# Both projections behind the first burst of a head pair, and the bilinear keys as two 64-column products

## The chip, the core and the metric

The kernel runs as one program on one core of a Trainium2 chip. The metric is the time of the device in microseconds (us). Three runs of the kernel before gave 3535.55 us as median (3535.48 to 3536.8). A profiled execution of its own gives every row shown below.

## The reference, cut to what matters

A transformer block in float32 on x of 8 batches x 1024 rows x 256 columns: attention with 16 heads of 64, added to x, then a feed-forward network. Only the attention is touched.

```
xn = norm(norm(x)) * gamma
q, k, v = heads(xn @ Wq), heads(xn @ Wkv)          # 16 heads of 64
q = rotary(q) * 64 ** -0.5 ; k = rotary(k)
kt = einsum('bhnd,hde->bhne', k, W_bilinear)        # the bilinear keys
attn = softmax(einsum('bhid,bhjd->bhij', q, kt)) ; out = (attn @ v) @ Wo
```

## The kernel before, in words

**Tiles.** Two heads (e = 0, 1) are a pair: 128 partitions, 64 for each head. 8 batches x 8 pairs make 64 pairs. The function `span(k, t, b)` exists once for each engine and is the program of one step, number t (k is the same counted so that its parity and its place in the batch are known). `pairs` runs t from -2 to 63. In step t the attention of pair t is computed (`attn`, t from 0), the row maxima of the scores of pair t + 1 (`prep`, t from -1 to 62), and the projections of pair t + 2 (`proj`, t to 61). The feed-forward network follows as a phase of its own.

**A step has four quarters** (q = 0 to 3). TensorE (PE) begins each with a *burst*: for each head 4 tiles of the scores of pair t, in parts high x high, low x high, high x low (and, for two of the four, the negated maxima as a fourth product, L790), woven with 4 products for the maxima of pair t + 1 (L829). The two heads use 64 rows of the array each. Then comes a middle part with products over the whole array, and then the products of probabilities and values (L971, "PV"), 64 columns of the array for each head. The middle parts are:
- quarter 0: key projection (L901) in two halves, to the banks "shared" (M) and X[0], and then `sums` (L841), four products of 32 columns that add the probabilities' partial sums, to M
- quarter 1: query projection (L901) in two halves, then the turn of the negated maxima of half 0 (`turn_max`, L834)
- quarter 2: value projection (L920), and the turn of a normed tile of x (L927)
- quarter 3: the bilinear keys (L944), one float32 product of 128 columns for each half (two instructions in the trace), then the turn of the maxima of half 1

**The order of the work** is written out by hand. Each engine works strictly in its program's order, and a wait holds all that stands behind it. The bursts' maxima products use three banks in turn, X[0], X[1], M (`bank_of`), so the 4th product of a burst waits for VectorE's (DVE) reduction of the 1st (`x_red`, L799).

**DVE**: in each quarter 8 reductions `row_max` (L711). Then in quarter 0 `rotate(t, K)` (L699, L701: two products with cosine and sine for each half) and `norm_z` (L607); in quarter 1 the low part of the queries `q_lo` (L721, `QL`, 128x1024 out of SBUF) for the pair projected in the step before, `rotate(t, Q)` and a small offset; in quarter 2 `x_low` and a small reciprocal; in quarter 3 the low parts of the keys (L747, one for each half, each after ScalarE's `k_hi`), then `statistics` of a tile of x (L628 to L633).

**ScalarE (ACT)**: 8 exponentials in each quarter (L538). Between them it seeds score banks with the negated maxima (`seed`, L509, four copies for a quarter; before quarters 0 and 1 with half 0, before 2 and 3 with half 1) and copies results out: in quarter 3 `k_hi` (L567, two), the turned maxima (L515), and `q_hi` (L578), which waits for the rotated queries and for the end of the burst.

**GpSimd (POOL)**: 14 additions of probabilities for a pair (L459), and one `rope` addition (L465) for the keys and one for the queries.

**SyncE's queue (SP)**, in order, in a step: swap of the keys' rotated rows (L316, 4 DMAs), `store_z`, swap of the queries, `sum_columns`, `max_rows(t, 0)` (L321, L324), load of x and, in every second step, of weights (L286), store of the tile; in every eighth step instead the load of a whole batch's x, `load_xt` (L306) and L408; then `max_seeds(t, 0)` (L332, 512 KB broadcast of the maxima to all partitions, after L324 has landed), `max_rows(t, 1)`, `store_inverse`, `max_seeds(t, 1)`, `load_inverse`.

The rotation keeps its sine product in one array for keys and queries, so `rotate(t, Q)` waits, before its sine product of a half, until the swap DMAs of the keys' half have landed (L700).

Of the kernel before, what the change touches and what calls it, by code (L numbers as in the profile page):

```python
# [179 lines left out]
def attention(nc, x, xt_scr, w_scr, z_scr, inv_scr, nm_scr, w_out, late, late_in, stage, XT, W, V, WB, prob, space, ident, gam, alpha, ffn_in, ffn_parts, next_loads):  # L180
    with ExitStack() as ctx:
# [91 lines left out]

        def cols(c):
            return slice(c * HALF, (c + 1) * HALF)

        @blk.sync
        def _(sp):
# [82 lines left out]
            def span(k, t, b):  # L361
                attn, prep, proj = has(k)
                if proj:
                    for c in two:
                        swap(K, t, c)
                if k >= 2:
                    for h in two:
                        store_z(k - 2, t - 2, h)
                if k == T - 2:
# [13 lines left out]
                if proj:  # L383
                    for c in two:
                        swap(Q, t, c)
# [96 lines left out]
        def _(act):  # L482
# [12 lines left out]
            def copy_sums(t):  # L495
                wait(act, l_made, 4 * t + 4)
                wait(act, l_in, 16 * t)
                nc.scalar.activation(sum_rows[:, :], M[:, :], ACT.Copy).then_inc(l_copied, 1)
# [12 lines left out]
            def max_row(t, h):  # L511
# [3 lines left out]
                nc.scalar.activation(nmt[32 * h:32 * h + 8, :], X[1][32 * h:32 * h + 8, 0:P], ACT.Copy).then_inc(nm_hi, 1)  # L515

            def span(k, t, b):
# [4 lines left out]
                for q in range(QUADS):  # L522
# [8 lines left out]
                    for jj in range(4):  # L531
                        n = 4 * q + jj
                        for e in (1, 0):
                            if attn:
# [3 lines left out]
                                nc.scalar.activation(prob[:, n % RING, e, :], S[e][n % 2][:, :], ACT.Exp).then_inc(exped[e], 1)  # L538
                    if proj and q == 2:
                        for c in two:  # L540
# [6 lines left out]
                                                 src.rearrange("p (a n) -> p a n", a=2), ACT.Copy).then_inc(v_copied, 1)  # L547
                    if q == 2 and has_tile(k):
# [14 lines left out]
                    if q == 3:  # L563
                        def keys(c):
                            wait(act, kt_made, 2 * (t + 2) + c + 1)
# [4 lines left out]
                        if prep:  # L570
                            max_row(t, 1)
# [14 lines left out]
        def _(dve):  # L586
# [116 lines left out]
            def span(k, t, b):  # L703
                attn, prep, proj = has(k)
                u = k % 2
                for q in range(QUADS):
# [11 lines left out]
                    if q == 1:  # L718
                        if prep:
                            wait(dve, hi_made[Q], t + 2)  # L720
                            nc.vector.tensor_tensor(QL[1 - u][:, :], rot[Q][:, :], QH[1 - u][:, :], ALU.subtract)\  # L721
                                .then_inc(lo_made[Q], 1)
                        if proj:
                            rotate(t, Q)
# [17 lines left out]
                    if q == 3:  # L742
                        if proj:
                            for c in two:
# [13 lines left out]
        def _(pe):  # L758
# [34 lines left out]
            def max_score(k, t, v, q, jj, e):  # L793
# [10 lines left out]
                elif q == 0 and i == 1:  # L804
                    wait(pe, nm_hi, 2 * (t + 1))
                elif q and i == 1:
                    wait(pe, x_red[1], 16 * (t + 1) + 4 * q)
                    if q == 2:
                        wait(pe, nm_hi, 2 * (t + 1) + 1)
                    if q == 3 and has_tile(k):  # L810
                        wait(pe, x_lo, 2 * (t + 3))
                elif q and not proj:
                    wait(pe, x_red[1], 16 * (t + 1) + 4 * q - (1 if i == 0 else 2))
                    if q == 1 and i == 2:
                        wait(pe, l_copied, t)
                elif q and i == 0:
                    if q < 3:
                        wait(pe, sin_made[q - 1], 2 * pp + 2)
                    else:
                        wait(pe, v_copied, 2 * pp + 2)  # L820
                elif q == 1:
                    wait(pe, sin_made[K], 2 * pp + 1)
# [575 lines left out]
```

## Time and profile before

| | us |
|---|---|
| median of three runs | 3535.55 |
| profiled execution, its own time | 3532.18 |
| its span, first to last instruction | 3530.2 |
| PE busy / DVE / POOL / ACT | 3433.8 / 2690.6 / 2619.9 / 2309.4 |
| one step in mid-kernel, four quarters | 45.13 (12.25, 11.23, 11.53, 10.12) |
| swap DMA, issue to landing (median) | 2.0 |
| seed DMA (512 KB), issue to landing: median, longest | 4.0, 10.9 |

How to read it: a busy share is an average over all stages. A timeline row is "start, length, engine, line, instruction, number of instructions merged", with the idle time in front and what ended it in brackets. Matmuls overlap, so distances between starts tell their rate, and their lengths don't.

### The profile page before, as it was taken

How to read it: one execution, taken by the hardware profiler on the slowest of the kernel's cores; microseconds unless marked ns; L12 is line 12 of the kernel's file. 1: busy time of each engine (PE TensorE's matmuls, PEld its weight loads, DVE VectorE, ACT ScalarE, POOL GpSimd, SP SyncE). 2: the span in 40 equal slices, each digit the busy share in tenths (PEclk: the TensorE clock that was granted, in tenths of full speed). 3: DMA queues.
4: the chain of work that ended last, by engine and by line, in shares of the span. 5: the costliest groups of instructions: out<-in, count | busy, mean ns of one | idle time of the engine just before them, and what ended most of it. 6: DMA issues, size and time to landing. Idle time of an engine off the chain costs nothing. (4 is left out here: it accounts for less than half of the span.)

```text
span 3530.2 us, 71270 instructions
## 1 busy us (share of the span) xinstructions
PE 3433.8 (97%) x21150; PEld 2213.1 (63%) x21150; DVE 2690.6 (76%) x4441; ACT 2309.4 (65%) x4402; POOL 2619.9 (74%) x1279
## 2 busy tenths in 40 slices
PE   6999999999999999999999999999999996999999
PEld 4655555555555555555555555566666663888888
DVE  6677777777777767777777777777777776899998
ACT  2666666767666767766666666667666674555555
POOL 2888888888888888888888888888888893222222
PEclk8999999999999999999999999999999998999999
DMA  5223332233333232332233333233322232333332
GB/s 199 81 93 117 100 98 91 93 113 100 99 98 117 100 101 94 115 100 99 94 116 100 100 100 112 100 100 100 118 91 90 71 111 71 92 97 98 98 97 68
DMA packets 255232, 355.81 MB, mean 101 GB/s; under 512 B 40236, under 2 KB 163628, under 8 KB 250412
## 3 DMA queue, kind: packets, MB, share of 16 engines
q1 hardware_dynamic: 245676, 343.35, 29.5%
q10 hardware_dynamic: 9216, 8.39, 0.7%
q8 instruction: 156, 2.56, 0.3%
q14 instruction: 184, 1.51, 0.1%
HBM read 219.55 MB, written 62.12 MB: 80 GB/s over the span
## 5 line engine op out<-in xcount | busy, mean ns | idle before, releaser
L459 POOL TENSOR_TENSOR prob_sum<-prob_sum,prob 128x1024 f32<-128x1024 f32 x762 | 1874.6, 2460 | 292.9 <-ACT prob L538 242.9
L538 ACT ACTIVATE prob<-scores 128x512 f32<-128x512 f32 x2048 | 1072.9, 600 | 377.7 <-PE scores L783 365.8
L711 DVE TENSOR_REDUCE row_max<-max_scores 128x1 f32<-128x512 f32 x1536 | 987.2, 683 | 429.9 <-PE max_scores L829 413.7
L971 PE MATMUL attn_out<-prob,v 128*64 128x512 f32 x4096 | 935.3, 598 | 0.0
L774 PE MATMUL scores<-q_hi,k_hi 64*128 64x512 f32 x2048 | 776.8, 416 | 10.4 <-ACT scores L509 6.6
L783 PE MATMUL scores<-q_lo,k_hi 64*128 64x512 f32 x2048 | 750.2, 395 | 0.0
L779 PE MATMUL scores<-q_hi,k_lo 64*128 64x512 f32 x2048 | 747.5, 394 | 1.8 <-issue 1.8
L971 PEld LDWEIGHTS attn_out<-prob,v 128*64 128x64 f32 x4096 | 271.3, 136 | 548.4 <-issue 546.7
L829 PE MATMUL max_scores<-k_hi,q_hi 64*128 64x512 f32 x1536 | 575.7, 427 | 6.5 <-DVE rows L701 2.7
L509 ACT ACTIVATE scores<-neg_max_seeds 128x512 f32<-128x512 f32 x1024 | 553.4, 603 | 11.6 <-DMA neg_max_seeds<-neg_max_halves 11.6
L774 PEld LDWEIGHTS scores<-q_hi,k_hi 64*128 64x128 f32 x2048 | 376.6, 185 | 282.6 <-issue 158.7
L790 PE MATMUL scores<-neg_max,ones_rows 64*128 64x512 f32 x1024 | 399.3, 392 | 0.0
L783 PEld LDWEIGHTS scores<-q_lo,k_hi 64*128 64x128 f32 x2048 | 374.4, 185 | 25.4
L459 POOL TENSOR_TENSOR prob_sum<-prob 128x1024 f32<-128x1024 f32 x127 | 304.7, 2399 | 102.7 <-ACT prob L538 102.7
L779 PEld LDWEIGHTS scores<-q_hi,k_lo 64*128 64x128 f32 x2048 | 358.2, 185 | 17.5
L1104 POOL TENSOR_TENSOR up_scale<-veps_b,halfpow 128x1 f32<-128x1 f32 x64 | 35.1, 549 | 426.7 <-DVE up_biased L1233 402.5
L711 DVE TENSOR_REDUCE row_max<-shared 128x1 f32<-128x512 f32 x512 | 347.6, 679 | 0.0
L465 POOL TENSOR_TENSOR rows<-rows 128x1024 f32<-128x1024 f32 x128 | 304.6, 2380 | 27.9 <-DMA rows<-rows 27.9
L829 PEld LDWEIGHTS max_scores<-k_hi,q_hi 64*128 64x128 f32 x1536 | 264.8, 185 | 51.6 <-DVE row_max L711 20.4
L901 PE MATMUL shared<-xt_batch,w_group 128*128 128x512 f32 x768 | 217.1, 419 | 10.7 <-issue 7.7
L829 PE MATMUL shared<-k_hi,q_hi 64*128 64x512 f32 x512 | 201.6, 394 | 0.3
L790 PEld LDWEIGHTS scores<-neg_max,ones_rows 64*128 64x128 f32 x1024 | 188.9, 184 | 16.5
(146 smaller groups left out, 4881.4 us busy)
## 6 DMA issues: line engine op xcount, KB each, us to landing
rows<-rows SPq DMA_DIRECT2D x512, 128.0 KB, 2.0
neg_max_seeds<-neg_max_halves SPq DMA_DIRECT2D x128, 512.0 KB, 4.0
w_group<-w_parts SPq DMA_DIRECT2D x30, 1536.0 KB, 6.9
attn_normalised<-z_stage SPq DMA_DIRECT2D x128, 256.0 KB, 2.1
v<-attn_normalised SPq DMA_DIRECT2D x64, 512.0 KB, 4.1
sum_inverted_rows<-sums_inverted SPq DMA_DIRECT2D x126, 256.0 KB, 4.9
x_turned_parts<-x_tile_parts SPq DMA_DIRECT2D x49, 256.0 KB, 3.0
xt_batch<-x_turned_parts SPq DMA_DIRECT2D x7, 1792.0 KB, 10.6
```

The costliest lines, as they stand in the source:

```text
L459: nc.gpsimd.tensor_tensor(sums_of(k, half), a, prob[:, n % RING, :, :], ALU.add).then_inc(added, 1)
L465: nc.gpsimd.tensor_tensor(rot[x][:, :], rot[x][:, :], swapped[x][:, :], ALU.add).then_inc(rot_made[x], 1)
L509: nc.scalar.activation(S[e][i][:, :], seeds[:, h, e, :], ACT.Copy).then_inc(seeded[e], 1)
L538: nc.scalar.activation(prob[:, n % RING, e, :], S[e][n % 2][:, :], ACT.Exp).then_inc(exped[e], 1)
L711: nc.vector.reduce_max(mx[1 - u][:, e, n // 2, n % 2:n % 2 + 1], bank_of(e, jj)[:, :], axis=AX.X)\
L774: nc.tensor.matmul(out, KH[u][rows(e), keys], QH[u][rows(e), q], start=n % 4 >= SEEDED, stop=False, skip_group_check=True)
L779: nc.tensor.matmul(out, KL[u][rows(e), keys], QH[u][rows(e), q], start=False, stop=False, skip_group_check=True)
L783: last = nc.tensor.matmul(out, KH[u][rows(e), keys], QL[u][rows(e), q], start=False, stop=n % 4 < SEEDED, skip_group_check=True)
L790: nc.tensor.matmul(out, onesr[rows(e), :], NM[rows(e), q], start=False, stop=True, skip_group_check=True).then_inc(s_made[e], 1)
L829: nc.tensor.matmul(bank_of(e, jj)[:, :], QH[v][rows(e), tile * P:(tile + 1) * P], KH[v][rows(e), cols(part)], start=True, stop=True).then_ ...
L901: last = nc.tensor.matmul(out, w[:, wp, kt, base:base + P], XT[:, xp, kt, cols(c)], start=m == 0, stop=m == len(order) - 1)
L971: nc.tensor.matmul(O[rows(e), :], V[k // 2 % 2][:, j, col:col + DH], prob[:, n % RING, e, :], start=j == 0, stop=j == 7).then_inc(pv_made[ ...
```

## The change

The query projection moves from quarter 1 to quarter 0, behind the key projection and in front of `sums`; quarter 1 keeps only its burst and PV. The turn of half 1's maxima moves from quarter 3 to quarter 0 of the next step, between the two projections; that of half 0 moves from quarter 1 to quarter 2. `sums` writes to X[1] and not to M. The bilinear keys become two products of 64 columns for each half. The copies on ACT, the rotation on DVE and SP's DMAs move with them. `q_lo` is made in quarter 3 of the step that projects it, behind the keys' low parts and in front of `statistics`, and not in quarter 1 of the next step. The core of the diff:

```
 SP span:
                 if proj: swap(K, t, c) for c in two
+                if attn:
+                    max_rows(t - 1, 1)
+                if proj:
+                    for c in two:
+                        swap(Q, t, c)
                 if k >= 2: store_z(k - 2, t - 2, h) for h in two
+                if k >= 1:
+                    sum_columns(t - 1)
+                if attn:
+                    max_seeds(t - 1, 1)
...
-                if proj: swap(Q, t, c) for c in two
-                if k >= 1:
-                    sum_columns(t - 1)
-                if prep:
-                    max_rows(t, 0)
                 if proj:
                     load_x / load_w / load_xt / store_x
                 if prep:
-                    max_seeds(t, 0)
-                    max_rows(t, 1)
+                    max_rows(t, 0)
                 if k >= 1:
                     store_inverse(t - 1)
                 if prep:
-                    max_seeds(t, 1)
+                    max_seeds(t, 0)
 ACT span:
+                    if attn and q < 3:
+                        seed(t, q + 1)
+                    if q == 0 and attn:
+                        max_row(t - 1, 1)
                     if proj and q == 2:
                         v copies
+                    if q == 2 and prep:
+                        if has_tile(k):
+                            wait(act, x_turned, t + 3)
+                        max_row(t, 0)
                     if q == 2 and has_tile(k):
                         x_hi copies
-                    if attn and q < 3:
-                        seed(t, q + 1)
...
-                    if q == 1 and prep:
-                        max_row(t, 0)
...
                         if proj:
                             keys(0)
-                        if prep:
-                            max_row(t, 1)
                         if proj:
                             keys(1)
 DVE span:
                     if q == 0:
                         if proj:
                             rotate(t, K)
-                    if q == 1:
-                        if prep:
-                            wait(dve, hi_made[Q], t + 2)
-                            nc.vector.tensor_tensor(QL[1 - u][:, :], rot[Q][:, :], QH[1 - u][:, :], ALU.subtract)\
-                                .then_inc(lo_made[Q], 1)
-                        if proj:
                             rotate(t, Q)
...
                                 nc.vector.tensor_tensor(KL[u][:, cols(c)], src, KH[u][:, cols(c)], ALU.subtract)\
                                     .then_inc(lo_made[K], 1)
+                            wait(dve, hi_made[Q], t + 3)
+                            nc.vector.tensor_tensor(QL[u][:, :], rot[Q][:, :], QH[u][:, :], ALU.subtract)\
+                                .then_inc(lo_made[Q], 1)
                         if has_tile(k + 1):
                             statistics(t + 1, 1 - u)
 PE span (max_score's waits follow: quarter 1 waits for sin_made[Q] and l_copied):
+            def project(t, x, c, p, w, order, free, count):
+                wait(pe, free, count)
+                base = 2 * P * (1 - x) + P * (p % 2)
+                for m, (xp, wp, kt) in enumerate(order):
+                    last = nc.tensor.matmul((M if c == 0 else X[0])[:, :], w[:, wp, kt, base:base + P], XT[:, xp, kt, cols(c)],
+                                            start=m == 0, stop=m == len(order) - 1)
+                last.then_inc(proj_made[x], 1)
...
+                            project(t, K, 0, p, w, order, x_red[1], 16 * (t + 1) + 2)
+                            project(t, K, 1, p, w, order, x_red[1], 16 * (t + 1) + 3)
+                        if attn:
+                            wait(pe, x_red[1], 16 * (t + 1) + (4 if prep else 0))
+                            turn_max(t - 1, 1)
+                        if proj:
+                            project(t, Q, 0, p, w, order, sin_made[K], 2 * pp + 1)
+                            project(t, Q, 1, p, w, order, sin_made[K], 2 * pp + 2)
...
+                        if prep:
+                            wait(pe, x_red[1], 16 * (t + 1) + 12)
+                            turn_max(t, 0)
                         if has_tile(k):
                             turns of x
...
-                                nc.tensor.matmul((M if c == 0 else X[0])[:, :], WB[:, p, :], rot[K][:, cols(c)],
-                                                 start=True, stop=True).then_inc(kt_made, 1)
-                        if prep:
-                            turn_max(t, 1)
+                                for e in two:
+                                    nc.tensor.matmul((M if c == 0 else X[0])[rows(e), :], WB[:, p, rows(e)], rot[K][:, cols(c)],
+                                                     start=True, stop=True).then_inc(kt_made, 1)
...
+                            wait(pe, nm_hi, 2 * t + 2)
                             sums(k - 1, t - 1)
```

## Rows read from the trace of the kernel before

**Rows 1.** The page, busy time of each engine over the span.
```profile
PE 3433.8 (97%) x21150; PEld 2213.1 (63%) x21150; DVE 2690.6 (76%) x4441; ACT 2309.4 (65%) x4402; POOL 2619.9 (74%) x1279
```
**Rows 2.** Waits of the whole span: waiter, releaser, us in total, times, longest.
```profile
DVE row_max L711 <- PE max_scores L829: 413.7, 368, 6.0
```
**Rows 3.** Busy time in the four quarters of one step, summed.
```profile
sum 45.13, PE 45.03 PEld 26.64 DVE 33.95 ACT 31.46 POOL 39.30; mean PE 11.26 PEld 6.66 DVE 8.49 ACT 7.87 POOL 9.83
```
**Rows 4.** Timeline of PE, quarter 3 to the 4th maxima product of quarter 0.
```profile
1486.40 0.39 PE L790 MATMUL scores<-neg_max,ones_rows 64*128 64x512 f32 x1
1486.72 1.12 PE L944 MATMUL shared<-rows,wb_blocks 128*128 128x512 f32 x2
1487.69 1.02 PE L944 MATMUL max_scores<-rows,wb_blocks 128*128 128x512 f32 x2
1488.55 0.27 PE L834 MATMUL max_scores<-ident,neg_max_cols 128*128 128x128 f32 x1
1488.75 3.65 PE L971 MATMUL attn_out<-prob,v 128*64 128x512 f32 x16
1492.33 0.50 PE L774 MATMUL scores<-q_hi,k_hi 64*128 64x512 f32 x1
1493.62 0.49 PE L829 MATMUL max_scores<-k_hi,q_hi 64*128 64x512 f32 x1
```
**Rows 5.** Timeline of PE: the key projection's second half, then quarter 1's middle part.
```profile
1498.38 1.52 PE L901 MATMUL max_scores<-xt_batch,w_group 128*128 128x512 f32 x6
...
1509.13 1.67 PE L901 MATMUL shared<-xt_batch,w_group 128*128 128x512 f32 x6
...
1512.02 0.27 PE L834 MATMUL max_scores<-ident,neg_max_cols 128*128 128x128 f32 x1
```
**Rows 6.** Timeline of DVE, end of quarter 3; the key's first sine product in quarter 0.
```profile
1489.77 0.69 DVE L747 TENSOR_TENSOR k_lo<-max_scores,k_hi 128x512 fp32r<-128x512 f32 x1 [0.57 <-ACT k_hi L567]
...
1491.34 0.15 DVE L633 TENSOR_SCALAR x_var<-x_mv 128x1 f32<-128x1 f32 x1 [0.20 <-DVE x_mv L631]
...
1499.18 0.68 DVE L701 TENSOR_TENSOR rows<-shared,rows 128x512 f32<-128x512 f32 x1
```
**Rows 7.** Timeline of ACT, end of quarter 3.
```profile
1489.15 0.60 ACT L567 ACTIVATE k_hi<-max_scores 128x512 fp32r<-128x512 f32 x1
1489.64 1.05 ACT L578 ACTIVATE q_hi<-rows 128x1024 fp32r<-128x1024 f32 x1
```
**Rows 8.** Timeline of POOL, from quarter 3 into quarter 0.
```profile
1482.22 12.23 POOL L459 TENSOR_TENSOR prob_sum<-prob_sum,prob 128x1024 f32<-128x1024 f32 x5
```
**Rows 9.** Line L721 over the whole span: least, median, most ns; first, last start.
```profile
L721 DVE TENSOR_TENSOR q_lo<-rows,q_hi x64: 1825/2861/3155, 57.8 to 2903.8; 128x1024 fp32r<-128x1024 f32 x64
```
**Rows 10.** Timeline, quarter 2: a reduction, and the weight load that waits for it.
```profile
1516.51 1.29 DVE L711 TENSOR_REDUCE row_max<-max_scores 128x1 f32<-128x512 f32 x2 [0.47 <-PE max_scores L829]
...
1517.25 0.18 PEld L829 LDWEIGHTS max_scores<-k_hi,q_hi 64*128 64x128 f32 x1 [0.23 <-DVE row_max L711]
```
**Rows 11.** Timeline of SP's queue: the keys' swap.
```profile
1500.10 2.52 SPq L316 DMA_DIRECT2D rows<-rows  x4
```
**Rows 12.** The page, DMA issues: number, KB each, median us to landing.
```profile
rows<-rows SPq DMA_DIRECT2D x512, 128.0 KB, 2.0
neg_max_seeds<-neg_max_halves SPq DMA_DIRECT2D x128, 512.0 KB, 4.0
```
**Rows 13.** Timeline of a step with the batch load: SP's queue, ACT, PE.
```profile
340.60 0.66 SPq L306 DMA_DIRECT2D xt_batch<-x_turned_parts  x1
...
343.01 0.34 SPq L332 DMA_DIRECT2D neg_max_seeds<-neg_max_halves  x1
...
354.05 2.16 ACT L509 ACTIVATE scores<-neg_max_seeds 128x512 f32<-128x512 f32 x4 [2.18 <-DMA neg_max_seeds<-neg_max_halves]
...
354.71 0.50 PE L774 MATMUL scores<-q_hi,k_hi 64*128 64x512 f32 x1 [1.12 <-ACT scores L509]
```
**Rows 14.** Busy time in one stretch of the start-up; the column behind POOL is the clock.
```profile
82.99:86.69 3.70, 3.70 (x20) 3.69 (x22) 2.67 (x5) 3.21 (x6) 0.00 (x0) 0.57 0.37 142
```

More of the change, by code:

```diff
@@ L564, in keys @@
                         def keys(c):
-                            wait(act, kt_made, 2 * (t + 2) + c + 1)
+                            wait(act, kt_made, 4 * (t + 2) + 2 * c + 2)
                             src = (M if c == 0 else X[0])[:, :]
@@ L803, in max_score @@
                     wait(pe, lo_made[K], 2 * (t + 1) + 2)
[L804 to L808, printed above, removed]
[L809 to L827 removed]
+                elif i == 1:
+                    if q == 0 or q == 2:
+                        wait(pe, x_red[1], 16 * (t + 1) + 4 * q)
+                    elif q == 1:
+                        if k >= 1:
+                            wait(pe, l_copied, t)
+                        elif attn:
+                            wait(pe, nm_hi, 2 * t + 2)
+                        else:
+                            wait(pe, x_red[1], 16 * (t + 1) + 4)
+                    else:
+                        wait(pe, nm_hi, 2 * (t + 1) + 1)
+                        if has_tile(k):
+                            wait(pe, x_lo, 2 * (t + 3))
+                elif q == 1 and proj:
+                    wait(pe, sin_made[Q], 2 * pp + (2 if i == 0 else 1))
+                elif q == 3 and proj:
+                    wait(pe, v_copied, 2 * pp + (2 if i == 0 else 1))
+                elif q:
+                    wait(pe, x_red[1], 16 * (t + 1) + 4 * q - (1 if i == 0 else 2))
                 tile, part = n // 2, n % 2
@@ L848, in sums_last @@
                 else:
-                    wait(pe, l_copied, T - 1)
                     wait(pe, added, 14 * (T - 1) + 7)
@@ L877, in span @@
                                 score(t, u, 4 * q + jj, e, what)
-                    if proj and q < 2:
-                        for c in two:
-                            out = (M if c == 0 else X[0])[:, :]
-                            if q == K and c == 0:
-                                batch = b + (k + 2) // PAIRS - k // PAIRS
-                                if p % 2 == 0 and k > 0:
-                                    pe.wait_ge(w_in[p // 2 % 2], 16 * (2 * batch + p // 4))
-                                if p == 0 and k > 0:
-                                    pe.wait_ge(xt_in, 16 * batch)
-                                    wait(pe, x_stored[1], 64 * batch)
-                                wait(pe, lo_made[K], 2 * (t + 1) + 1)
-                                wait(pe, x_red[1], 16 * (t + 1) + 2)
-                            elif q == Q and c == 0:
-                                if not prep:
-                                    wait(pe, sin_made[K], 2 * pp + 1)
-                                wait(pe, x_red[1], 16 * (t + 1) + 6)
-                            else:
-                                wait(pe, x_red[1], 16 * (t + 1) + 4 * q + 3)
-                                if q == Q and not prep:
-                                    wait(pe, sin_made[K], 2 * pp + 2)
-                            base = 2 * P * (1 - q) + P * (p % 2)
-                            for m, (xp, wp, kt) in enumerate(order):
-                                last = nc.tensor.matmul(out, w[:, wp, kt, base:base + P], XT[:, xp, kt, cols(c)],
-                                                        start=m == 0, stop=m == len(order) - 1)
-                            last.then_inc(proj_made[q], 1)
@@ L904, in span @@
-                    if q == 1 and prep:
-                        turn_max(t, 0)
+                    if q == 0:
+                        if proj:
+                            batch = b + (k + 2) // PAIRS - k // PAIRS
+                            if p % 2 == 0 and k > 0:
+                                pe.wait_ge(w_in[p // 2 % 2], 16 * (2 * batch + p // 4))
+                            if p == 0 and k > 0:
+                                pe.wait_ge(xt_in, 16 * batch)
+                                wait(pe, x_stored[1], 64 * batch)
+                            wait(pe, lo_made[K], 2 * (t + 1) + 1)
+                            project(t, K, 0, p, w, order, x_red[1], 16 * (t + 1) + 2)
[3 more added lines that the diff above has]
+                            turn_max(t - 1, 1)
+                        if proj:
+                            project(t, Q, 0, p, w, order, sin_made[K], 2 * pp + 1)
+                            project(t, Q, 1, p, w, order, sin_made[K], 2 * pp + 2)
@@ L928, in span @@
                             last.then_inc(x_turned, 1)
+                    if q == 2 and prep and not proj:
+                        wait(pe, x_red[1], 16 * (t + 1) + 12)
+                        turn_max(t, 0)
                     if k == T - 1 and q == 0:
```

26 lines of the change are left out of this document (7 added, 19 removed).

## The prediction

> **What bounds the kernel now.** I read the page first: PE is busy 97% of the span, every other engine 76% or less [rows 1]. The reader is to see that only something that lengthens or shortens PE's own sequence moves the time. The clock of mid-kernel is full. Then one step, quarter by quarter: of 45.13 us PE is busy 45.03, DVE 33.95, POOL 39.30 [rows 3]. So PE has no hole to give; about 62 steps of 45.1 us are some 2,800 of the 3,530 us, and the start-up and the feed-forward phase are not touched. Third, the waits: DVE waits for PE's maxima products, 413.7 us in all [rows 2]; so it has time on average, but it works in order, and what counts is where its time lies. That is read from the timelines of PE, DVE, ACT and POOL around the places that the change moves [rows 4 to 8].
>
> **Part 1: PE's sequence.** Between bursts and PV the array changes its tile mode (64 rows, whole array, 64 columns). What one change costs: the last burst product starts at 1486.40 and products of a burst start 0.23 apart, the first keys product starts at 1486.72, so the gap is 0.1; and the first product after it is slow, 0.97 against 0.86 for the second [rows 4], another 0.1.
> - Removed in quarter 1: gap 0.1, 1509.13 to 1512.02 = 2.89, turn and change 0.20 (as 1488.55 to 1488.75) = 3.19 [rows 4, 5].
> - Removed in quarter 3: 0.1 + 1486.72 to 1488.75 = 2.13 [rows 4].
> - Added in quarter 0: the query projection with no change in front, 2.89 - 0.11 = 2.78; the turn 0.1 (half of the 0.20). Its wait: the key projection's second half starts at 1498.38 and ends about 1499.76, the turn 0.1 later; bank M comes free with DVE's sine product at 1499.18 + 0.68 = 1499.86 [rows 5, 6], so 0.1 is lost. X[0] is free at 1501.2, before the second half needs it. Sum 2.98.
> - Added in quarter 1: one direct change from burst to PV. No row shows it. From below 0.1 (the gap alone), from above 0.3 (the 0.23 into the whole array and 0.1 out of it). I take 0.15, near the gap, because PV's weights are 64 columns.
> - Added in quarter 2: a turn, 0.1.
> - Added in quarter 3: 0.15 + two pairs of 64-column products. The pairs of PV are the nearest rows: 8 instruction pairs from 1488.75 to 1492.33 less a change of 0.15 are 0.43 each, so 0.86 for a half and 0.05 more for the first: 1.92 [rows 4]. The split itself thus gains nothing (0.86 before); what it gains is that no change stands between it and PV.
> - Quarter 2's burst: its 4th maxima product now waits for a reduction that is late, since DVE comes out of `q_lo` and the rotation at its start [rows 10]: 0.1 is given back.
>
> Sum: 2.98 + 0.15 + 0.1 + 1.92 - 0.1 = 5.05 against 5.32, so 0.27 less in a step, rounded to 0.25. 62 steps: **-15 us** (bounds +4 to -30).
>
> A rule of the Trainium skill (TensorEngine Tiling (Array Packing), Key Properties) says that a change of tiling mode drains the engine. By it alone the change, which takes the changes in a step from 13 to 11, could only win; the rows above say how little.
>
> **Part 2: `q_lo` in front of the next burst.** This is what I expect to decide. Quarter 3 in the trace's times, as it becomes: second keys half starts 1487.68 on PE, ends 1.02 later at 1488.70; `k_hi` at 1488.75 (0.4 earlier than now, the copy of the maxima no longer stands ahead); `q_hi` 0.49 behind it, at 1489.24, ends 1490.29 [rows 4, 7]. `q_lo` needs `q_hi`: 1490.31. It takes 2.86 (median), 1.83 at least, 3.16 at most [rows 9]. The least is the first one, in the start-up, where POOL isn't adding yet; here POOL adds without a break from 1482.22 to 1494.45 [rows 8], and since it will have more to catch up (below) I take the median: 1493.17. Behind it on DVE stands `statistics`: from the end of the second `k_lo` (1490.46) to the end of L633 (1491.49) 1.03 [rows 6]: 1494.20. Only then come the reductions of the next burst. The first takes 0.68 and releases PE 0.06 later (1516.51 + 0.68 to 1517.25 [rows 10]): 1494.9.
>
> PE starts that burst at 1486.77 + 0.91 + 0.86 + 3.58 = 1492.1, and its 4th maxima product stands 1.29 in (1492.33 to 1493.62 [rows 4]): 1493.4. It waits 1.5 us, and everything behind it on PE waits too, the scores among them, because PE is in order. Nothing gives this back: PE has no idle time, and later DVE work follows the burst. At the least `q_lo` (1.83) the wait is 0.5, at the most 1.8.
> - 47 steps have all of this: 47 x 1.5 = **+70 us**.
> - 9 late steps have no `statistics`: 0.5 each, **+5 us**.
> - 7 follow a batch load and are part 3's.
>
> In quarter 1 DVE loses `q_lo` and the rotation, which have no one waiting there, so nothing is won beyond the 0.1.
>
> **Part 3: the seeds behind the batch load.** The maxima of half 0 are now turned in quarter 2 and stored by SP behind the loads, so `max_seeds(t, 0)` can be issued only when the small store has landed. In a common step: store issued about 1.3 us after quarter 2's x_low, landed 2 later, seeds 4.0 [rows 12] behind that, some 2 us before ACT wants them (1490.3): hidden. In the 7 steps with a batch load the transfers queue: seeds issued at 343.01, right behind the load of 340.60, were waited for until 354.05, and PE started its burst at 354.71 after 1.12 idle [rows 13]. Now the small store queues behind the load (lands about 352.6), and the seeds' 4.0 begin there: 356.6, PE at 357.3, 2.6 later, and 2.8 against the earlier start of part 1. The wait on DVE is hidden in it. 7 x 2.8 = **+20 us** (bounds: 0 if the small store overtakes, 7 x 4.1 = 29 if it lands with what is now the seeds' landing).
>
> PE is then idle some 4 us in one piece. The start-up has a stretch of 3.70 us at 0.57 of the clock after such idling [rows 14]: 1.6 lost. I take it for these 7: **+11 us** (bounds 0 and 7 x 1.9, all of it at half clock). The Trainium skill (TensorE: Matmul & The Clock Gate, section on HAM oscillation) has the rule that a long idle piece puts the clock back to 1.2 GHz. By that rule 3626 stands, without it 3615.
>
> **What I cost at nothing.** The query rotation on DVE: its sine products wait for the keys' swap (issues from 1500.10, 0.63 apart, 2.0 to landing: about 1502.8 and 1504.1 [rows 11, 12]); it ends about 1504.8, `norm_z` by 1507.8, and quarter 1's burst starts at 1507.5 with its first reduction due 0.5 later. Cover: the longer quarter 0. If the swaps landed 1 us later, up to 0.7 a step would show (+40). Half 1's seeds: SP passes them behind both swaps, `store_z` and `sum_columns`, issue about 1508.2, landed 1512.2, wanted by ACT at about 1512.8 and by PE 2 us later. POOL: 39.3 of 45.1 us; in the short quarter 1 its additions come at 2.4 us each behind exponentials that come faster, so it ends a step's additions 3 us later than now, but `sums` waits until 10 us into the next step. Its ring of 8 leaves a half step of slack.
>
> **Sum.** -15 + 70 + 5 + 20 + 11 = +91 on the profiled execution's 3532.2: 3623. The median of the runs stands 3.4 above that execution: **3626 us**.
>
> **Rivals.**
> - *A: `q_lo` fits* (chance 0.06 to 0.1 with B). POOL idles at that moment and `q_lo` takes 1.83 or less, or `q_hi` comes earlier. Against it: 12.23 us of unbroken additions over this very place [rows 8]. With the batch steps as in part 3 but no stall elsewhere the time is 3535.5 - 15 + 31 = 3551; a slower by 0.4%.
> - *B: the other side, faster.* The two mode changes saved are all that shows: needs `q_lo` plus `statistics` done within 2.1 us after `q_hi` (1490.3 to 1492.6, the first reduction's due time), which an uncontended DVE at 1.2 would do, and the seeds not queued. Then 3535.5 - 15 = 3520. It decides below 1.3 us for `q_lo`; the least measured is 1.83. Chance 0.09.
> - *C: a further wait in every step.* Half 1's seeds or the swaps come too late, 0.7 us in 62 steps on top: 3670. SP has 8 more issues ahead of these seeds than now. Chance 0.12.
> - *D: A and B mixed, within 0.2%:* 0.05.
>
> **How the numbers follow.** My forecast 0.68, A 0.06, B 0.09, C 0.12, D 0.05. A measurement tells this kernel from no change beyond about 0.2% (7 us). Slower: 0.68 + 0.06 + 0.12 = 0.86; same 0.05; faster 0.09. The forecast's own range is the bounds of `q_lo` (0.5 to 1.8 in 47 steps: -47 to +14), of part 1 and of part 3: 3555 to 3655. With half of C: 3552 to 3665.
>
> **What would show it.** In the changed trace DVE's `q_lo` stands between `k_lo` and `statistics` with some 2.9 us; in quarter 0 PE's weight load for a maxima product waits about 1.5 us for DVE row_max, some 50 times, 70 us in all; ACT's seeds wait for their DMA some 4 to 5 us, 7 times; a common step takes about 46.4. If `q_lo` takes under 2 us, or the first reduction of quarter 0 starts with the burst, part 2 is wrong and with it the forecast.

## The result, and the profile after

| | before | changed |
|---|---|---|
| median of 4 runs, us | 3535.52 (3535.17 to 3536.8) | 3590.4 (3587.79 to 3593.84) |
| ratio | | 1.0155, 95% interval 1.0143 to 1.0168 |
| profiled execution, its own time | 3532.18 | 3587.79 |
| its span | 3530.2 | 3585.9 |

The change costs 55 us; 91 were forecast. The page's first part of the changed kernel (busy time, share of the span, instructions) answers to [rows 1]:

```profile
PE 3443.1 (96%) x21406; PEld 2226.9 (62%) x21406; DVE 2589.4 (72%) x4441; ACT 2299.3 (64%) x4402; POOL 2619.0 (73%) x1279
```

PE's busy time grew by 9 us and the span by 56: the rest is PE waiting. For what, the waits of the changed kernel say (waiter, releaser, us in total, times, longest):

```profile
PEld max_scores L828 <- DVE row_max L717: 68.5, 74, 2.0
ACT scores L513 <- DMA neg_max_seeds<-neg_max_halves: 57.2, 42, 4.5
...
PE max_scores L828 <- DVE row_max L717: 38.2, 51, 1.3
```

The first and the last group are one stall, seen at the weight load and at the product (PE idle 51 times before a maxima product): it is the one that was forecast for quarter 0. Of ACT's 57.2 us of waiting for seeds, 29 are the seven steps with a batch load (3.98 to 4.49 each); most of the rest are 29 short waits in front of quarter 2, 25 us in all, the longest 1.7. The place itself, PE's timeline of the changed kernel, answers to [rows 4]:

```profile
1512.73 0.49 PE L777 MATMUL scores<-q_hi,k_hi 64*128 64x512 f32 x1
...
1516.90 0.39 PE L793 MATMUL scores<-neg_max,ones_rows 64*128 64x512 f32 x1
1517.23 1.08 PE L946 MATMUL shared<-rows,wb_blocks 128*64 128x512 f32 x4
1518.13 1.03 PE L946 MATMUL max_scores<-rows,wb_blocks 128*64 128x512 f32 x4
1518.99 3.60 PE L966 MATMUL attn_out<-prob,v 128*64 128x512 f32 x16
1522.53 0.50 PE L777 MATMUL scores<-q_hi,k_hi 64*128 64x512 f32 x1
...
1524.98 0.49 PE L828 MATMUL max_scores<-k_hi,q_hi 64*128 64x512 f32 x1 [0.81 <-DVE row_max L717]
```

The 4th maxima product stands 2.45 us behind the burst's start and not 1.29. DVE's timeline at the same place, answering to [rows 6], tells why:

```profile
1520.81 2.44 DVE L750 TENSOR_TENSOR q_lo<-rows,q_hi 128x1024 fp32r<-128x1024 f32 x1 [0.25 <-ACT q_hi L584]
...
1524.13 0.15 DVE L639 TENSOR_SCALAR x_var<-x_mv 128x1 f32<-128x1 f32 x1 [0.20 <-DVE x_mv L637]
1524.24 1.29 DVE L717 TENSOR_REDUCE row_max<-max_scores 128x1 f32<-128x512 f32 x2
```

The first product that this reduction reads started at 1522.5; the reduction starts 1.7 us later, behind `q_lo` and `statistics`. `q_lo` is 2.44 long here.

**The steps, added up.** I took the start of each burst, of its 4th maxima product, of its last product and of PV for all 63 steps in both traces. Median distances, us:

| quarter | before: burst, middle, whole | changed: burst, middle, whole |
|---|---|---|
| 0 | 4.24, 4.42, 12.25 | 5.30, 7.34, 16.24 |
| 1 | 4.22, 3.38, 11.19 | 4.23, 0.32, 8.13 |
| 2 | 4.36, 3.62, 11.55 | 4.18, 3.73, 11.48 |
| 3 | 4.18, 2.35, 10.11 | 4.17, 2.09, 9.80 |

"Middle" is from the last burst product's start to PV's start. The 4th maxima product of quarter 0 went from 1.29 to 2.41 behind the burst's start, that of quarter 2 from 1.47 to 1.29. By steps, counted from quarter 1's first product to the next step's: 46 common ones +28.5 us, 7 with a batch load +21.1 (48.9 to 50.4 each, 46.1 to 47.1 before), 9 late ones without `statistics` +2.9, one at the loop's end +1.2; together 53.8 (the terms are rounded) of the 55.7 by which the span grew.

A batch step in the timelines of the changed kernel (SP's queue, ACT, PE), answering to [rows 13]:

```profile
345.37 0.65 SPq L309 DMA_DIRECT2D xt_batch<-x_turned_parts  x1
...
348.40 0.34 SPq L327 DMA_DIRECT2D neg_max_halves<-neg_max_rows  x1
...
356.74 0.32 SPq L335 DMA_DIRECT2D neg_max_seeds<-neg_max_halves  x1
...
360.57 2.16 ACT L513 ACTIVATE scores<-neg_max_seeds 128x512 f32<-128x512 f32 x4 [4.19 <-DMA neg_max_seeds<-neg_max_halves]
...
361.23 0.57 PE L777 MATMUL scores<-q_hi,k_hi 64*128 64x512 f32 x1 [3.02 <-ACT scores L513]
```

The small store of the maxima (348.40) stands behind the load (345.37) and isn't through before 356.7, 8.3 us later; where the seeds stand ahead of the load (experiment 5) SP issues them 5.5 us behind the store. The busy times and the clock of these 10 us (columns as in [rows 14]):

```profile
355.00:365.00 10.00, 6.97 (x35) 4.63 (x33) 6.80 (x10) 5.56 (x10) 8.39 (x4) 0.83 0.45 133
```

After the idle time the clock is 0.83 on the mean of the stretch. It is not low throughout: from 361.23 to 364.70, the first part of the burst, the granted clock is 0.54, near the lower of its two levels (1.2 GHz of 2.4), and from 365 to 367 it is 1.00 again. PE had idled 3.02 us before it fell.

### The profile page after: what moved, and what is told of

It reads as the page before. It is cut to its first block and busy times, and to the rows that moved or that the text cites. A ratio compares the mean times of both kernels' runs of the same rounds, so it can differ in the third digit from the quotient of the medians.

```text
span 3585.9 us, 71834 instructions
## 1 busy us (share of the span) xinstructions
PE 3443.1 (96%) x21406; PEld 2226.9 (62%) x21406; DVE 2589.4 (72%) x4441; ACT 2299.3 (64%) x4402; POOL 2619.0 (73%) x1279
## 3 DMA queue, kind: packets, MB, share of 16 engines
q1 hardware_dynamic: 245676, 343.35, 29.5%
q14 instruction: 185, 1.52, 0.1%
## 5 line engine op out<-in xcount | busy, mean ns | idle before, releaser
L513 ACT ACTIVATE scores<-neg_max_seeds 128x512 f32<-128x512 f32 x1024 | 553.4, 602 | 57.8 <-DMA neg_max_seeds<-neg_max_halves 57.2
L469 POOL TENSOR_TENSOR rows<-rows 128x1024 f32<-128x1024 f32 x128 | 307.0, 2398 | 19.8 <-DMA rows<-rows 18.2
L839 PE MATMUL max_scores<-xt_batch,w_group 128*128 128x512 f32 x768 | 200.4, 397 | 0.0
```

The source lines that it names most:

```text
L469: nc.gpsimd.tensor_tensor(rot[x][:, :], rot[x][:, :], swapped[x][:, :], ALU.add).then_inc(rot_made[x], 1)
L513: nc.scalar.activation(S[e][i][:, :], seeds[:, h, e, :], ACT.Copy).then_inc(seeded[e], 1)
L839: last = nc.tensor.matmul((M if c == 0 else X[0])[:, :], w[:, wp, kt, base:base + P], XT[:, xp, kt, cols(c)], start=m == 0, stop=m == len( ...
```

## The experiments

Ten kernels ran, each beside the kernel before on its chip (medians of that 3534.85 to 3536.79).

**1. `q_lo` back to quarter 0** (between the two rotations, so it keeps a place without anyone waiting):

```
 DVE, quarter 0:            rotate(t, K)
+                           q_lo of pair t + 1
                            rotate(t, Q)
 DVE, quarter 3:            keys' low parts
-                           q_lo of pair t + 2
```

> The changed kernel with one edit: q_lo is made again in front of the query rotation, now in quarter 0 between the two rotations, and not in quarter 3. Theory 'place' (q_lo with statistics behind it keeps DVE from the next burst's first reduction): the 4th maxima product of quarter 0 stands 1.29 us into its burst again (2.41 in the changed kernel), the common step goes from 45.67 to about 44.6 us, and the time from 3590 to about 3533. Rival 'load' (DVE has too much to do between the bursts of quarter 3 and quarter 1, wherever it stands): the query rotation and norm_z end 2.5 us later, the 4th maxima product of quarter 1 goes from 1.29 to 2 or more, and the time stays between 3570 and 3595.

Measured: 3557.1 (3550.79 to 3573.99), ratio 1.0056 (1.0039 to 1.0072). The 4th maxima product of quarter 0 is back at 1.29 (PE's timeline, first two rows below), and quarter 0 lost 1.09 a step. But the time lies 24 us above what I expected, and a new wait is there: quarter 2's burst waits for half 1's seeds in many steps. In the profiled execution (3573.99) quarter 0 took 966.7 us over the 63 steps against 1020.9 in the changed kernel, but quarter 1 523.6 against 511.9 and quarter 2's bursts 298.3 against 268.2. SP, ACT and PE in one of them:

```profile
1488.47 0.50 PE L830 MATMUL max_scores<-k_hi,q_hi 64*128 64x512 f32 x1
...
1489.75 0.50 PE L830 MATMUL max_scores<-k_hi,q_hi 64*128 64x512 f32 x1
...
1015.51 0.33 SPq L335 DMA_DIRECT2D neg_max_seeds<-neg_max_halves  x1
...
1021.87 2.15 ACT L513 ACTIVATE scores<-neg_max_seeds 128x512 f32<-128x512 f32 x4 [4.38 <-DMA neg_max_seeds<-neg_max_halves]
...
1022.53 0.62 PE L779 MATMUL scores<-q_hi,k_hi 64*128 64x512 f32 x1 [2.12 <-ACT scores L513]
```

SP takes these seeds behind the queries' swap, `store_z` and `sum_columns`. `q_lo` now stands in front of the queries' rotation on DVE and delays it, and with it the swap and the seeds: SP starts their issue 5.4 us ahead of the time at which PV is through and quarter 2's burst could start (median of the steps), against 6.6 in the changed kernel and 6.6 in experiment 2, which has little stall either. With 4.0 to landing and ACT's four copies behind (2.15), 5.4 is too little. Experiment 6 tests this. So this wait is the repair's own price and not part of the change.

**2. `statistics` moved to quarter 2, `q_lo` left in quarter 3:**

```
 DVE, quarter 2:  + statistics(t + 1)   (in front of x_low)
 DVE, quarter 3:  - statistics(t + 1)   (behind q_lo)
```

> The changed kernel with statistics (1.1 us of DVE) moved from the end of quarter 3 to quarter 2, where DVE is idle for 3.3 us before x_low; q_lo stays in quarter 3. Theory 'place': the wait of quarter 0 shrinks to that of the steps that have no statistics (4th maxima product at 1.60 and not 2.41), 47 steps x 0.8 = 38 us less, 3552. Rival (the wait is set by something else than DVE's queue, as the seeds or the bank): no difference, 3590.

Measured: 3545.7 (3538.8 to 3548.85), ratio 1.003 (1.002 to 1.0039). DVE and PE at the start of a quarter 0:

```profile
1541.33 2.57 DVE L752 TENSOR_TENSOR q_lo<-rows,q_hi 128x1024 fp32r<-128x1024 f32 x1 [0.25 <-ACT q_hi L584]
1543.82 1.28 DVE L717 TENSOR_REDUCE row_max<-max_scores 128x1 f32<-128x512 f32 x2
```
```profile
1543.05 0.49 PE L828 MATMUL max_scores<-k_hi,q_hi 64*128 64x512 f32 x1
...
1544.55 0.50 PE L828 MATMUL max_scores<-k_hi,q_hi 64*128 64x512 f32 x1
```

Without `statistics` behind it a `q_lo` of 2.57 costs 0.2 and not 1.1. On the median of the steps the 4th product stands 1.52 behind the burst's start. So the sum `q_lo` + `statistics` is what has to fit, as the prediction had it.

**3. Seeds ahead of the batch load:**

```
 SP, step with load_xt:
+    max_rows(t, 0); max_seeds(t, 0)
     load_xt(b + 1)
...
-    max_rows(t, 0) ... max_seeds(t, 0)   (in the other steps they stay)
```

> The changed kernel with SP's order changed in the 7 batch steps alone: max_rows(t, 0) and max_seeds(t, 0) stand ahead of the batch load. Theory 'queue' (the small store and then the seeds stand behind 2 MB of batch load): those 7 steps, 49.5 us now, fall to a common step's 45.7 with DVE's wait, 7 x 3.8 = 27 us less, 3563; the clock in them stays full. Rival (the memory traffic as such slows the step, whatever the order): under 5 us less, 3585 to 3590. If the batch load now comes too late for the next key projection, PE waits at it and the gain is less.

Measured: 3560.8, ratio 1.007 (1.0053 to 1.0087). The time from PV to the next burst in quarter 3, all steps, fell from 246.6 to 224.6: as expected, the batch steps' loss is the queue's order.

**4. Keys as one product of 128 columns, `q_lo` in quarter 0:**

```
-  for e in two: matmul(bank[rows(e), :], WB[:, p, rows(e)], rot[K][:, cols(c)])
+  matmul(bank[:, :], WB[:, p, :], rot[K][:, cols(c)])
```

> The kernel q0_qlo (no DVE wait in front of quarter 0's burst, if theory 'place' holds) with the bilinear keys as one 128-column product for each half again. What a tile mode costs between the keys and PV: 0.10 to 0.15 us a step by the rows (the first product of a mode is 0.1 slow, and a gap of 0.1), so 62 steps give 6 to 10 us more than q0_qlo, 3540 to 3543. Rival (two 64-column products cost more than one of 128 columns, and the split loses): less than q0_qlo.

Measured: 3589.5 (3578.13 to 3598.52), ratio 1.0151 (1.0124 to 1.0177), 32 above experiment 1. The keys of a step, with PV behind them:

```profile
1519.90 1.12 PE L947 MATMUL shared<-rows,wb_blocks 128*128 128x512 f32 x2
1520.87 1.02 PE L947 MATMUL max_scores<-rows,wb_blocks 128*128 128x512 f32 x2
1521.82 3.65 PE L967 MATMUL attn_out<-prob,v 128*64 128x512 f32 x16
```

From the last burst product to PV: 2.24 against 2.09, and PV 3.58 against 3.53; quarter 3 takes 0.20 more, 12.6 us in 63 steps. My expectation of 3540 to 3543 was taken from that of experiment 1 and fell with it; of its 6 to 10 us for the mode, 12.6 came. Of the 32 between the medians, 20 are therefore not shown to be the keys'. The two profiled executions lie only 16 apart (3573.99 and 3589.83), and quarter 3 has 13 of these. Both kernels have the late seeds of half 1, and their runs spread over 20 us and more, so the medians say little beyond quarter 3.

**5. All repairs together:** experiments 1 and 3, and half 1's seeds directly behind their maxima:

```
 SP:  swap(K) ... max_rows(t - 1, 1)
+     max_seeds(t - 1, 1)
      swap(Q) ... store_z ... sum_columns
-     max_seeds(t - 1, 1)
```

> All three mends on the changed kernel: q_lo in quarter 0 between the rotations, SP's max_seeds(t - 1, 1) directly behind max_rows(t - 1, 1) (ahead of the queries' swap, store_z and sum_columns), and max_rows(t, 0), max_seeds(t, 0) ahead of the batch load. Theory: every wait of PE that the change brought is gone and what stays is its saving. The best steps of q0_qlo take 44.5 us against 45.1 before, the late ones 44.2 against 44.5; 47 x 0.6 + 9 x 0.3 + 7 batch steps x 1.9 = 44 less, 5 more in the start-up: about 3497. Rival (the three queues only push the waits on, to quarter 1's burst or to the swap): 3520 or more, with a 4th maxima product past 1.4 in some quarter.

Measured: **3495.4** (3491.23 to 3496.17), ratio 0.9893 (0.9876 to 0.9909), the fastest of all kernels here. SP of it in a batch step, and PE at the start of quarter 0 of a common step (a common step now takes 44.53, the seven batch steps 44.5 to 45.2):

```profile
339.05 0.35 SPq L327 DMA_DIRECT2D neg_max_halves<-neg_max_rows  x1
344.59 0.34 SPq L335 DMA_DIRECT2D neg_max_seeds<-neg_max_halves  x1
345.80 0.66 SPq L309 DMA_DIRECT2D xt_batch<-x_turned_parts  x1
```
```profile
1350.59 0.72 PE L832 MATMUL max_scores<-k_hi,q_hi 64*128 64x512 f32 x2
...
1351.88 0.49 PE L832 MATMUL max_scores<-k_hi,q_hi 64*128 64x512 f32 x1
```

**6. Experiment 1 with only half 1's seeds moved:**

> The kernel q0_qlo with SP's max_seeds(t - 1, 1) moved ahead of the queries' swap. Theory 'late seeds' (quarter 2's burst waits for half 1's seeds, which SP issues 13 us into the step behind the swap, store_z and sum_columns, and the wait then lowers the clock of that burst): quarter 1 takes 8.1 us and quarter 2's burst 4.2 in every step (sums 512 and 264 over the 63 steps in place of 524 and 298), so 3572 of the profiled run goes to about 3525, and the runs agree within 3 us again. Rival (the wait is DVE's, through the late query rotation): no change.

Measured: 3528.1 (10 runs, 3522.46 to 3531.79), ratio 0.998 (0.997 to 0.9989). Over all steps quarter 1 took 511.7 and quarter 2's bursts 262.8. So the late seeds of half 1 were 29 us of experiment 1's time (issued now 10.6 us ahead of quarter 2's burst); the 33 from here to experiment 5 are the batch steps, the one thing in which the two kernels differ. The runs still spread over 9 us and not 3.

**7. The kernel before, with nothing but `q_lo` moved** to the end of quarter 3 (the edit is the diff's own, without the rest):

> The kernel before with one edit alone: q_lo is made at the end of quarter 3, as in the changed kernel, and not in quarter 1. Theory 'place': the 4th maxima product of quarter 0 comes at about 2.7 us and not at 1.29; 47 steps x 1.4 + 9 x 0.5, less 0.2 in each quarter 2: 3535 + 66 + 4 - 12 = 3593. Rival (the wait comes from the changed kernel's other moves, as POOL running later): under 3550.

Measured: 3566.2 (3565.39 to 3566.76), ratio 1.0093 (1.0076 to 1.011). DVE and PE:

```profile
1511.90 2.20 DVE L746 TENSOR_TENSOR q_lo<-rows,q_hi 128x1024 fp32r<-128x1024 f32 x1 [0.26 <-ACT q_hi L578]
...
1515.09 1.29 DVE L711 TENSOR_REDUCE row_max<-max_scores 128x1 f32<-128x512 f32 x2
```
```profile
1515.84 0.49 PE L828 MATMUL max_scores<-k_hi,q_hi 64*128 64x512 f32 x1 [0.66 <-DVE row_max L711]
```

One edit alone makes the kernel 0.9% slower. The 4th maxima product of quarter 0 stands 2.14 behind the burst's start on the median, 0.85 later than before. The mechanism of part 2 is shown; its size isn't the 1.4 us a step that I had put in, because `q_lo` took 2.20. Over the 63 steps quarter 0's bursts grew from 276.7 to 318.0, and quarter 2's fell from 272.8 to 263.5: with `q_lo` out of quarter 1, DVE is in time for quarter 2's first reduction.

**8. The kernel before, with nothing but the keys as two products of 64 columns:**

> The kernel before with the bilinear keys as two 64-column products for each half, and nothing else: the turn of the maxima still stands between them and PV. Theory (the split gains only where it joins PV's mode; here it adds two mode changes, keys to turn to PV): 0.1 to 0.2 us a step more, 3541 to 3548. Rival (64-column pairs are quicker by themselves): below 3530.

Measured: 3538.6 (10 runs, 3535.75 to 3541.58), ratio 1.001 (1.0001 to 1.002).

```profile
1535.24 0.39 PE L790 MATMUL scores<-neg_max,ones_rows 64*128 64x512 f32 x1
1535.56 1.08 PE L945 MATMUL shared<-rows,wb_blocks 128*64 128x512 f32 x4
1536.47 1.03 PE L945 MATMUL max_scores<-rows,wb_blocks 128*64 128x512 f32 x4
1537.43 0.33 PE L834 MATMUL max_scores<-ident,neg_max_cols 128*128 128x128 f32 x1
1537.69 0.65 PE L972 MATMUL attn_out<-prob,v 128*64 128x512 f32 x2
```

The time is below the expected 3541. With the turn still between keys and PV the split costs 0.10 a step (2.45 for 2.35). With the turn moved away it gains 0.20 (experiment 4): of the two places tried, it pays only in this one.

**9 and 10. GpSimd's additions made short**, in the changed kernel and in the kernel before:

```
-  tensor_tensor(sums, a, prob[:, n % RING, :, :], ALU.add)
+  few = all columns if j == 1 else 64 columns          # of 512 for each head
+  tensor_tensor(sums[.., few], a[.., few], (a constant if j == 1 else prob)[.., few], ALU.add)
```

> Left out: of the seven additions of probabilities that GpSimd makes in each half step, the first adds a constant tile at full width and the other six add only the first 64 of 512 columns of each head. Waits, order and DMAs are those of the changed kernel. Theory: q_lo is long in its new place because VectorE and GpSimd take turns on it (it takes what is left of the addition then running and about 1.08 us more). With short additions q_lo should take about 1.2 us (its length in the start-up, where GpSimd adds nothing), the first reduction of quarter 0 is in time, its 4th maxima product starts about 1.3 us after the burst's start instead of 2.41, and the 58 us that quarter 0's bursts lost come back: about 3532. Rival (q_lo's 2.44 to 2.58 us is its own length behind q_hi, from the memory or the semaphores, and not GpSimd's doing): 3590 as the changed kernel.

> The same work left out of the kernel before. Control: nothing on the path waited for GpSimd's additions or for q_lo there, so the time stays within 10 us of 3535, and q_lo falls from 2.86 to about 1.2 us. If it gains as much as the changed kernel does, the short additions help by something else than the stall in quarter 0.

Measured: 3534.6 (10 runs, 3530.77 to 3536.87), ratio 0.9993 (0.9984 to 1.0003), and 3521.7 (3520.79 to 3523.16), ratio 0.9956 (0.9939 to 0.9972). DVE and PE of the first at the start of a quarter 0:

```profile
1539.24 1.23 DVE L754 TENSOR_TENSOR q_lo<-rows,q_hi 128x1024 fp32r<-128x1024 f32 x1 [0.25 <-ACT q_hi L588]
...
1541.50 1.29 DVE L721 TENSOR_REDUCE row_max<-max_scores 128x1 f32<-128x512 f32 x2 [0.17 <-PE max_scores L832]
```

The reduction now waits for PE and not PE for it. Over the 63 steps quarter 0's bursts took 281.6 us against 335.1 in the changed kernel: 53.5 of the 58.4 that they had lost need GpSimd's long additions. The rival is refuted. The two kernels stand 13 us apart where 55 had been.

The control wasn't clean. It gained 14 us, more than the 10 that I had allowed, and its `q_lo` fell only to 2.50: there it stands beside GpSimd's `rope` addition (L469), which this edit left at full length. And its premise was wrong. In the kernel before something did wait for `q_lo`: DVE came out of `q_lo`, the rotation and the offset 0.27 after the start of quarter 2's burst, so the first reduction started 0.73 and the 4th maxima product 1.48 behind it, against 0.54 and 1.29 where DVE is free in time. In the control these are 0.54 and 1.29, and quarter 2's bursts fell from 272.8 to 263.4, as they did in experiment 7. These 9 us are as much as the two profiled executions lie apart (3532.18 and 3523.16); the rest of the 14 I leave open.

## Why the prediction was right in direction and too high in size

**Part 1, PE's sequence: right, somewhat too small.** Forecast -0.27 a step; outside the stall the medians give -3.06 in quarter 1 (forecast -3.04), +2.92 in quarter 0 (+2.98), +0.11 in quarter 2 (+0.1), -0.31 in quarter 3 (-0.21), and -0.18 in quarter 2's burst (-0.1): -0.52. The direct change from burst to PV took this (PE's timeline of the changed kernel, quarter 1):

```profile
1497.16 0.39 PE L793 MATMUL scores<-neg_max,ones_rows 64*128 64x512 f32 x1
1497.48 3.65 PE L966 MATMUL attn_out<-prob,v 128*64 128x512 f32 x16
```

0.32 less the 0.23 of a burst product: 0.1, where I had taken 0.15 between bounds of 0.1 and 0.3. Quarter 3 gives 0.10 more than forecast: the same change from the burst, now into the keys, costs 0.1 and not 0.15, and PV behind the keys takes 3.53 and not 3.58. The keys themselves came as forecast, 1.76 (1517.23 to 1518.99) for 1.77. Quarter 2's burst gives 0.08 more and quarter 0 0.06. In 63 steps this is 16 us more gain than forecast.

**Part 2, the step that was mis-sized.** Its chain is right link by link. Counted from the start of the keys' second half: `q_hi` forecast at +1.56, measured +1.60; `q_lo` starts at +2.63, measured +2.68; the next burst +4.42, measured +4.40; `statistics` 1.03 behind `q_lo`, measured 1.03 (1524.28 less 1523.25). What failed is "I take the median: 1493.17", `q_lo` at 2.86. It is 2.44 here and 2.57 on the median, and the stall is 1.12 and not 1.5. This view gives least, median and longest of `q_lo`, first of the changed kernel, then of experiment 7, of experiment 5 and of experiment 9; it answers to [rows 9]:

```profile
L750 DVE TENSOR_TENSOR q_lo<-rows,q_hi x64: 1225/2576/3087, 41.7 to 2939.3; 128x1024 fp32r<-128x1024 f32 x64
```
```profile
L746 DVE TENSOR_TENSOR q_lo<-rows,q_hi x64: 1224/2198/2575, 42.6 to 2922.3; 128x1024 fp32r<-128x1024 f32 x64
```
```profile
L728 DVE TENSOR_TENSOR q_lo<-rows,q_hi x64: 1215/1862/2928, 53.0 to 2852.5; 128x1024 fp32r<-128x1024 f32 x64
```
```profile
L754 DVE TENSOR_TENSOR q_lo<-rows,q_hi x64: 1224/1226/1227, 42.3 to 2888.9; 128x1024 fp32r<-128x1024 f32 x64
```

One instruction, four lengths: its median belongs to its place. What GpSimd is doing when it starts sets it. In the kernel before, GpSimd and DVE:

```profile
1509.84 2.41 POOL L459 TENSOR_TENSOR prob_sum<-prob_sum,prob 128x1024 f32<-128x1024 f32 x1
...
1512.33 3.24 POOL L459 TENSOR_TENSOR prob_sum<-prob_sum,prob 128x1024 f32<-128x1024 f32 x1
```
```profile
1510.47 2.86 DVE L721 TENSOR_TENSOR q_lo<-rows,q_hi 128x1024 fp32r<-128x1024 f32 x1
```

When `q_lo` starts, the addition has 1509.84 + 2.41 - 1510.47 = 1.78 to go, and `q_lo` takes 1.78 + 1.08. This is no accident of one step. In the traces of the kernel before, the changed kernel and experiments 5 and 7 there are 256 `q_lo`; 250 start during an addition of probabilities, and each of these ends 1.08 or 1.09 us after that addition does. Five start with GpSimd idle and take 1.22 or 1.23. The addition behind is stretched in turn, from 2.4 to 3.24: it ends 2.2 to 2.3 after `q_lo`. So the two engines don't share; the one that came second waits for the other's whole instruction.

The sixth is the first `q_lo` of the kernel before, from which the prediction has its least length. It took these 1.83 us for the length beside an idle GpSimd. That reading was wrong: a `rope` addition ran beside it and had 0.74 to go, and 0.74 + 1.08 is 1.82 again. GpSimd and DVE in the start-up of the kernel before:

```profile
56.20 2.36 POOL L465 TENSOR_TENSOR rows<-rows 128x1024 f32<-128x1024 f32 x1 [14.51 <-DMA rows<-rows]
```
```profile
57.82 1.82 DVE L721 TENSOR_TENSOR q_lo<-rows,q_hi 128x1024 fp32r<-128x1024 f32 x1
```

The turns are not taken by every DVE instruction. `k_lo`, which has one input in PSUM and one in SBUF, keeps its length beside the same additions; least, median and longest in the kernel before:

```profile
L747 DVE TENSOR_TENSOR k_lo<-shared,k_hi x64: 680/691/693, 38.7 to 2885.2; 128x512 fp32r<-128x512 f32 x64
```

The Trainium skill (SBUF — State Buffer, SBUF: two separate sides) has exactly this rule for a DVE instruction with two SBUF inputs against a GpSimd instruction that reads SBUF: the pair of ports is an exclusive lock held for a whole instruction. The rows agree as to who waits and for how long; that ports are the reason is the page's word, and no run here shows it. The prediction used neither this rule nor the phase, and so took a median of one phase for another phase; 47 x 0.38 = 18 us of the miss, 0.29 of the 0.38 from the two medians of `q_lo`, 2.86 and 2.57.

**Part 3: right in place and order, too high in sum.** The queue is as forecast: store behind the load, seeds behind the store, seven waits of ACT of 4.0 to 4.5 us. PE waits 3.02 at this point against 1.12, not the 4 that I had. From PV to the burst the seven steps took 46.2 us against 29.8 before: +16.4, forecast 20. The clock's term was right in itself: the seven bursts behind the wait take 41.6 us in experiment 6, where `q_lo` doesn't delay them, and 29.5 in experiment 5, 12 us for the 11 forecast. But the kernel before already took 34.9 in them, with idle pieces of its own (0.48 for ACT in the step at 354.71), and in the changed kernel they take 42.2: only 7.3 came on top. The seven steps cost +21; with their share of part 1 the forecast was +29.

**Costed at nothing.** The query rotation and `norm_z` cost nothing on PE, rightly: quarter 1's 4th maxima product stands at 1.29 as before. For GpSimd the slack that I gave was too large: ACT waited 32 times, 27.3 us in all, for one of its additions before an exponential, each time some 3 us into quarter 0, which it never did before. PE's rows show no cost of it: the burst there grew by 1.06, no more than the 1.12 by which the 4th product is late. In experiment 5 these waits are gone. For half 1's seeds I forecast a landing 0.6 before ACT wants them; ACT waited for them some 30 times, 25 us in all, but quarter 2's bursts take 4.18 on the median. The cover was that thin: the 1.2 us that experiment 1 takes from it (6.6 to 5.4) became 29 us. Rival C (a further wait in every step) did not come in the change, and that is how near it stood.

**The sum.** Forecast: common steps 47 x 1.25 = +59, late +3, batch +29. Measured +28.5 (46 steps), +2.9, +21.1, and +1.2 at the loop's end. So of the 91 less 54, some 30 are the common steps (18 by `q_lo`, 12 by part 1) and 8 the batch steps. The direction did not hang on the misread 1.83, since GpSimd does add at that place; but rival B was weighed with it. Of the rivals, B (faster by 15 if `q_lo` fits and the seeds aren't queued) names the very conditions that experiment 5 makes; it gained 40, some 33 by PE's sequence (63 x 0.52) and up to 10 by the batch steps, whose waits the kernel before had too. B's own time for `q_lo` and `statistics`, 2.1 us, is 2.3 by its times (1490.3 to 1492.6); its bound of 1.3 for `q_lo` fits that, and experiment 9, with 1.23, is in time.

## What to carry to other kernels

A step moved onto an engine that works in order has to fit into the gap in front of the next instruction that the bound engine waits for; sum everything behind the latest input (here `q_hi`, then `q_lo`, then `statistics`) and compare it with that due time before counting what the move saves. For a DVE instruction with two SBUF inputs beside a busy GpSimd, take its length alone and add what is left of the GpSimd instruction at its start (here 1.08 + rest, against 1.22 alone); a median from another place does not carry over. "Alone" has to be looked up in the other engine's timeline, too: the shortest one on record need not be it. A repair has to be read in the same way as a change: moving `q_lo` in front of the queries' rotation used up 1.2 us of the lead that the seeds behind it had.

## What the runs showed that I had not expected

- The turn-taking of DVE and GpSimd to within 0.02 us: rest of the running addition + 1.08, and 3.24 for the next addition instead of 2.4; and `k_lo`, with one input in PSUM, untouched by it.
- A change of tile mode straight from 64 rows to 64 columns has a gap of 0.1, like one to the whole array; the 64-column products of the keys, two pairs, take 1.76 to the start of PV, where the two 128-column products take 1.92 (1519.90 to 1521.82).
- A late transfer cost more than the wait: in the step of experiment 1 shown above PE idled 2.12, and the burst behind it took 5.74 and not 4.18; the granted clock was 0.54 from 1022.5 to 1026.
